# fp8 rounding in the second stage: a scaled magnitude from ScalarE, and two instructions of VectorE in place of four

### Which function is being tuned?

```python
def quant_dequant_act_1x128(x):            # rows: one scale for 128 values of a row
    amax = jnp.max(jnp.abs(xb), axis=-1, keepdims=True)
    safe = jnp.maximum(amax, ACT_EPS)
    q = (xb * (FP8_MAX / safe)).astype(jnp.float8_e4m3fn)
    return (q.astype(jnp.float32) * (safe / FP8_MAX)).reshape(E, M, K)
def quant_dequant_weight_128x128(w):       # contexts: one scale for a block of 128 x 128
    ...
    q = (wb * (FP8_MAX / safe)).astype(jnp.float8_e4m3fn)
...
x = x + einsum('emk,enk->emn', xq, wq)     # xq: rows of layernorm(x), wq: ctx_2048, both rounded
x = x + ffn0(_layernorm(x))                # silu(x Wg * gs) * (x Wu * us), times Wd, 1408 hidden
x = x + attention(_layernorm(x), ctx_2048, mask)
x = x + hadamard_ffn(_layernorm(x))        # 2048 hidden, ternary weights
```

### What was edited?

For tiles 2 to 15 and contexts 1 to 3, ScalarE writes one more array after it has scaled the values: their magnitude times 2^20 - 1. VectorE no longer makes the power of two. It takes the larger of the magnitude and a floor, and adds it to the value in the same instruction, then does the same again with a subtraction. The start stage (tiles 0 and 1, context 0) is as it was. The magnitudes of rows lie in the two arrays that held the power and the grid; those of a context part overwrite its unscaled values, where the grid was. In the order of work, the grids are taken out of VectorE's `b_group`, and each `a_magnitude` or `context_magnitude` stands behind its scaling in ScalarE's.

```diff
+E4M3_SPLIT = 2.0 ** 20 - 1.0
+E4M3_FLOOR = 1.5 * 2.0 ** 14
...
+        a_abs = [a_pow, a_grid]
...
+            def context_magnitude(e, b):
+                act.wait_ge(c_scaled, 4 * e + b + 1)
+                nc.scalar.activation(ctxT[:, e % 2, b, :], wdq[:, e % 2, b, :], ACT.Abs, scale=E4M3_SPLIT).then_inc(c_abs, 1)
...
+            def a_magnitude(j):
+                u = j % 2
+                act.wait_ge(a_v_r, 4 * j + 4)
+                if j < 4:
+                    act.wait_ge(a_round, rounded(1))
+                nc.scalar.activation(a_abs[u], a_v[u], ACT.Abs, scale=E4M3_SPLIT).then_inc(a_abs_r, 1)
...
@@ ScalarE, b_group
                 if more:
                     a_scale(n1)
+                    a_magnitude(n1)
...
                 if odd and following < B:
                     context_scaled(following, 0)
+                    context_magnitude(following, 0)
...
                 if odd and following < B:
                     context_scaled(following, 1)
                     context_scaled(following, 2)
+                    context_magnitude(following, 1)
+                    context_magnitude(following, 2)
                 if n0 + 2 < NT:
                     a_scale(n0 + 2)
+                    a_magnitude(n0 + 2)
                 if sums[g] + 2 < sums[g + 1]:
                     weight_sums(sums[g] + 2)
                 if odd and following < B:
                     context_scaled(following, 3)
+                    context_magnitude(following, 3)
...
@@ VectorE
             def context_rounding(e, b):
...
-                dve.wait_ge(c_grid, 8 * e + 2 * b + 2)
-                V.tensor_tensor(w, w, grid, ALU.add).then_inc(c_round, 1)
+                dve.wait_ge(c_abs, 4 * (e - 1) + b + 1)
+                V.scalar_tensor_tensor(w, grid, E4M3_FLOOR, w, ALU.max, ALU.add).then_inc(c_round, 1)
                 dve.wait_ge(c_round, rounds_by(e, b) - 1)
-                V.tensor_tensor(w, w, grid, ALU.subtract).then_inc(c_round, 1)
+                V.scalar_tensor_tensor(w, grid, E4M3_FLOOR, w, ALU.max, ALU.subtract, reverse1=True).then_inc(c_round, 1)
...
             def a_rounding(j):
...
-                dve.wait_ge(a_round, n + 2)
-                V.tensor_tensor(a_t, a_v[u], a_grid, ALU.add).then_inc(a_round, 1)
+                dve.wait_ge(a_abs_r, j - 1)
+                dve.wait_ge(a_round, rounded(j - 1))
+                V.scalar_tensor_tensor(a_t, a_abs[u], E4M3_FLOOR, a_v[u], ALU.max, ALU.add).then_inc(a_round, 1)
...
-                V.tensor_tensor(a_q[u] if j < 2 else a_qh[u], a_t, a_grid, ALU.subtract).then_inc(a_round, 1)
+                V.scalar_tensor_tensor(a_qh[u], a_abs[u], E4M3_FLOOR, a_t, ALU.max, ALU.subtract, reverse1=True).then_inc(a_round, 1)
...
@@ VectorE, b_group
                 if not odd and e < B and g:
-                    context_grid(e, 0)
-                if more:
-                    a_grids(n0)
-                if not odd and e < B and g:
                     context_rounding(e, 0)
-                    context_grid(e, 1)
...
                     a_parts(n0, 0)
-                    a_grids(n1)
                 b_hidden(g, 5)
                 if more:
                     a_rounding(n1)
                 b_hidden(g, 6)
...
-                if g == 0:
-                    context_grid(1, 0)
```

More of the change, by code:

```diff
@@ L174, in fused_blocks @@
         c_round = sem("c_round")
+        c_abs = sem("c_magnitudes")
         gu_in, dn_in = sem("gate_up_in"), sem("down_in")
@@ L208, in fused_blocks @@
         a_part = sem("a_part_added")
+        a_abs_r = sem("a_magnitudes")
         a_back_r = sem("a_back_scales")
@@ L243, in tiles, with rounded @@
                 body(k, k % 2)
+        def rounded(j):
+            return 4 * j + 4 if j < 2 else 2 * j + 6
         def rounds_by(e, b):
@@ L343, in a_turn @@
                 u = j % 2
-                sp.wait_ge(a_round, 4 * j + 4)
+                sp.wait_ge(a_round, rounded(j))
                 sp.wait_ge(a_mm, j - 1)
@@ L609, in a_scale @@
                 act.wait_ge(a_smalls, 3 * j + 3)
-                wait(act, a_round, 4 * j - 4)
+                wait(act, a_round, rounded(j - 2) if j >= 2 else 0)
                 for b in range(KD):
@@ L613, in a_scale @@
                                          scale=a_sm[:, u, 2, b:b + 1]).then_inc(a_v_r, 1)
+            def a_magnitude(j):
[4 more added lines that the diff above has]
+                nc.scalar.activation(a_abs[u], a_v[u], ACT.Abs, scale=E4M3_SPLIT).then_inc(a_abs_r, 1)
             def a_back(j):
                 u = j % 2
-                act.wait_ge(a_round, 4 * j + 4)
+                act.wait_ge(a_round, rounded(j))
                 act.wait_ge(a_back_r, j + 1)
@@ L715, in b_group @@
                     context_scaled(1, 0)
+                    context_magnitude(1, 0)
                 b_silu(g, 6)
@@ L722, in b_group @@
                     context_scaled(1, 1)
+                    context_magnitude(1, 1)
                 b_silu(g, 7)
@@ L725, in b_group @@
                     context_scaled(1, 2)
+                    context_magnitude(1, 2)
                 b_high(g, 6)
@@ L747, in b_group @@
                     context_scaled(1, 3)
+                    context_magnitude(1, 3)
                 if odd and following < B:
                     context_scaled(following, 0)
+                    context_magnitude(following, 0)
                 b_high(g, 10)
@@ L787, in _ @@
             a_scale(2)
+            a_magnitude(2)
             act.wait_ge(row_in, 64)
@@ L1071, in context_scales, with context_grid @@
                 V.tensor_scalar(crel[:, e, :], csd[:, e, :], ctop[:, e, 1:2], None, ALU.mult).then_inc(c_rel, 1)
-            def context_grid(e, b):
-                w, grid = wdq[:, e % 2, b, :], ctxT[:, e % 2, b, :]
-                dve.wait_ge(c_scaled, 4 * e + b + 1)
+            def context_grid(b):
+                w, grid = wdq[:, 0, b, :], ctxT[:, 0, b, :]
+                dve.wait_ge(c_scaled, b + 1)
                 V.tensor_scalar(grid.bitcast(i32), w.bitcast(i32), EXPONENT, None, ALU.bitwise_and).then_inc(c_grid, 1)
-                dve.wait_ge(c_grid, 8 * e + 2 * b + 1)
+                dve.wait_ge(c_grid, 2 * b + 1)
                 V.tensor_scalar(grid, grid, E4M3_LEAST, ROUND_E4M3, ALU.max, ALU.mult).then_inc(c_grid, 1)
@@ L1081, in context_rounding @@
                 w, grid = wdq[:, e % 2, b, :], ctxT[:, e % 2, b, :]
-                dve.wait_ge(c_grid, 8 * e + 2 * b + 2)
-                V.tensor_tensor(w, w, grid, ALU.add).then_inc(c_round, 1)
+                if e == 0:
+                    dve.wait_ge(c_grid, 2 * b + 2)
+                    V.tensor_tensor(w, w, grid, ALU.add).then_inc(c_round, 1)
+                    dve.wait_ge(c_round, rounds_by(e, b) - 1)
+                    V.tensor_tensor(w, w, grid, ALU.subtract).then_inc(c_round, 1)
+                    return
+                dve.wait_ge(c_abs, 4 * (e - 1) + b + 1)
+                V.scalar_tensor_tensor(w, grid, E4M3_FLOOR, w, ALU.max, ALU.add).then_inc(c_round, 1)
                 dve.wait_ge(c_round, rounds_by(e, b) - 1)
-                V.tensor_tensor(w, w, grid, ALU.subtract).then_inc(c_round, 1)
+                V.scalar_tensor_tensor(w, grid, E4M3_FLOOR, w, ALU.max, ALU.subtract, reverse1=True).then_inc(c_round, 1)
             def a_stats(j):
@@ L1121, in a_grids @@
                 dve.wait_ge(a_v_r, 4 * j + 4)
-                wait(dve, a_round, n)
+                wait(dve, a_round, rounded(j - 1) if j else 0)
                 V.tensor_scalar(a_pow.bitcast(i32), a_v[u].bitcast(i32), EXPONENT, None, ALU.bitwise_and).then_inc(a_round, 1)
@@ L1128, in a_rounding @@
                 u, n = j % 2, 4 * j
-                dve.wait_ge(a_round, n + 2)
-                V.tensor_tensor(a_t, a_v[u], a_grid, ALU.add).then_inc(a_round, 1)
-                dve.wait_ge(a_round, n + 3)
+                if j < 2:
+                    dve.wait_ge(a_round, n + 2)
+                    V.tensor_tensor(a_t, a_v[u], a_grid, ALU.add).then_inc(a_round, 1)
+                    dve.wait_ge(a_round, n + 3)
+                    wait(dve, a_xdq_r, 4 * j - 4)
+                    V.tensor_tensor(a_q[u], a_t, a_grid, ALU.subtract).then_inc(a_round, 1)
+                    return
+                dve.wait_ge(a_abs_r, j - 1)
+                dve.wait_ge(a_round, rounded(j - 1))
+                V.scalar_tensor_tensor(a_t, a_abs[u], E4M3_FLOOR, a_v[u], ALU.max, ALU.add).then_inc(a_round, 1)
+                dve.wait_ge(a_round, rounded(j) - 1)
                 if j >= 4:
@@ L1134, in a_rounding @@
                 else:
-                    wait(dve, a_xdq_r, 4 * j - 4)
-                V.tensor_tensor(a_q[u] if j < 2 else a_qh[u], a_t, a_grid, ALU.subtract).then_inc(a_round, 1)
+                    dve.wait_ge(a_xdq_r, 4 * j - 4)
+                V.scalar_tensor_tensor(a_qh[u], a_abs[u], E4M3_FLOOR, a_t, ALU.max, ALU.subtract, reverse1=True).then_inc(a_round, 1)
             def a_residual(j):
@@ L1194, in _ @@
```

(17 more changed lines are left out.)

### What does the profiler show before the change?

How to read it: one execution, slowest core, us unless ns; L and a number is a source line. 1 busy time by engine, 2 the same in 40 slices (tenths; PEclk the granted TensorE clock), 3 DMA queues, 4 the chain that set the end, 5 groups by cost and what they waited for, 6 DMA issues and landing times.

```text
span 708.7 us, 12364 instructions
## 1 busy us (share of the span) xinstructions
PE 646.4 (91%) x4055; PEld 375.1 (53%) x4086; DVE 585.3 (83%) x1331; ACT 471.2 (66%) x965; POOL 363.6 (51%) x277
## 2 busy tenths in 40 slices
PE   1689799999999999998999999897999999999996
PEld 0266466757675766663444444453545555545543
DVE  6989899999999889357989874777888888888875
ACT  3746467766776656377878742576778888778734
POOL 2022131313232323057867630069899999899970
PEclk9999999999999999999999999999999999999999
DMA  8981324343431332707999950344666755665611
GB/s 201 236 295 23 75 63 116 78 119 84 102 97 39 97 84 62 240 27 203 259 306 287 242 105 18 72 84 69 113 107 128 132 115 104 141 125 115 110 58 45
DMA packets 173194, 88.21 MB, mean 124 GB/s; under 512 B 150610, under 2 KB 152658, under 8 KB 172116
## 3 DMA queue, kind: packets, MB, share of 16 engines
q1 hardware_dynamic: 167252, 71.94, 45.5%
q10 hardware_dynamic: 3408, 11.27, 4.9%
q0 software_dynamic: 2480, 4.33, 3.4%
HBM read 51.20 MB, written 4.19 MB: 78 GB/s over the span
## 4 chain that ended last, share of the span: by engine, by line
PE 32%; DVE 31%; ACT 13%; issue 12%; POOL 7%; DMA 4%; DVEq 0%; POOLq 0%; ACTq 0%; SPq 0%
PE ps L1741 7%; PE ps L1836 6%; PE ps L1818 6%; PE ps L1756 4%; DVE y_sm L1564 4%; DMA arena<-arena 3%; PE ps L1894 3%; DVE X L1150 3%; DVE arena L1241 2%; POOL arena L563 2%; POOL arena L564 2%; DVE ps L1524 2%; ACT arena L931 2%; PE ps L1693 2%; ACT arena L914 2%
## 5 line engine op out<-in xcount | busy, mean ns | idle before, releaser
L1741 PE MATMUL ps<-arena 128*128 128x256 f16 x1408 | 161.2, 274 | 10.7 <-DVE arena L1241 5.5
L1741 PEld LDWEIGHTS ps<-arena 128*128 128x128 f16 x1408 | 136.3, 98 | 36.9 <-DVE arena L1241 8.9
L491 POOL TENSOR_TENSOR arena<-arena 128x256 f16<-128x256 f32 x88 | 57.7, 675 | 181.9 <-ACT arena L666 181.5
L1894 PE MATMUL ps<-arena 128*128 128x512 bf16 x486 | 115.8, 380 | 7.5 <-ACT arena L883 4.0
L563 POOL TENSOR_TENSOR arena<-arena 128x1024 f32<-128x1024 f32 x44 | 103.8, 2359 | 31.8 <-DVE arena L1538 28.5
L564 POOL TENSOR_TENSOR arena<-arena 128x1024 f32<-128x1024 f32 x44 | 104.0, 2363 | 0.0
L1894 PEld LDWEIGHTS ps<-arena 128*128 128x128 bf16 x512 | 47.9, 98 | 65.2 <-DVE arena L1530 7.7
L1756 PE MATMUL ps<-arena 128*128 128x512 f16 x352 | 78.6, 379 | 3.5 <-POOL arena L491 3.4
L659 ACT ACTIVATE arena<-ps,gs 128x256 f32<-128x256 f32 x88 | 40.7, 466 | 51.8 <-PE ps L1741 51.8
L1836 PE MATMUL ps<-arena 128*128 128x512 f16 x256 | 57.7, 379 | 4.0 <-DVE arena L1497 2.8
L1966 PE MATMUL ps<-arena 128*128 128x512 bf16 x251 | 59.1, 379 | 2.0 <-ACT arena L961 1.8
(11 more groups left out here) (167 smaller groups left out, 1189.2 us busy)
## 6 DMA issues: line engine op xcount, KB each, us to landing
arena<-in_ctx_t SPq DMA_DIRECT2D x5, 1024.0 KB, 6.4
arena<-in_wg_t SPq DMA_DIRECT2D x16, 256.0 KB, 3.9
arena<-in_wu_t SPq DMA_DIRECT2D x16, 256.0 KB, 4.6
arena<-in_wd_t SPq DMA_DIRECT2D x16, 256.0 KB, 5.3
arena<-in_wu_t ACTq DMA_DIRECT2D x4, 1024.0 KB, 6.2
arena<-in_wd_t ACTq DMA_DIRECT2D x4, 1024.0 KB, 6.5
out_x<-X SPq DMA_DIRECT2D x16, 256.0 KB, 2.5
X<-in_x SPq DMA_DIRECT2D x3, 1024.0 KB, 13.5
```

Of the source, the lines that this page charges most:

```text
L491: nc.gpsimd.tensor_tensor(hl[:, c, at:at + 2 * P], b_h[n % 4], hh[:, c, at:at + 2 * P], ALU.subtract).then_inc(b_hl_r, 1)
L1741: last = M(bank(n % 2)[:, 2 * P * i:2 * P * i + 2 * P], W[:, b, c * P:c * P + P], part[:, b, at:at + 2 * P], start=(b == 0 and part is xhT ...
L1894: last = M(bank(2 * (n % 2) + i), d_qT[u][:, b, :], W[:, b, D * n:D * n + D], start=(b == 0), stop=(b == KD - 1))
```

### What were the times without the change?

| | before |
|---|---|
| median of 3 runs | 711.0 us (706.18 to 711.53) |
| profiled execution, its own time | 710.6 us |
| profiled execution, span of the trace | 708.7 us |
| granted TensorE clock, mean | 0.995 of full speed |
| busy over the span: TensorE, VectorE, ScalarE | 646.4, 585.3, 471.2 us |
| busy in 60 to 80 us: TensorE, VectorE, ScalarE | 16.48, 17.70, 12.70 of 20 us |
| busy in 80 to 100 us | 16.99, 19.54, 12.98 of 20 us |
| busy in 160 to 180 us | 19.02, 19.36, 13.26 of 20 us |
| busy in 180 to 200 us | 19.68, 18.61, 14.22 of 20 us |
| busy in 280 to 300 us | 20.00, 9.27, 8.18 of 20 us |

### What was expected?

It took TensorE and VectorE as both nearly full in the second stage, with the end moving only by TensorE's returned idle time. Sum: 711 - 3 - 2 + 2 = 708, then 707.5 us for a shorter chain; range 700 to 713 us.

### Faster or slower?

Change in run time: +0.52%.

The kernel after the change takes 715.5 us (median of 20 runs), the kernel before 712.0 us (median of 20 runs made beside them): a ratio of 1.0052 with a 95% interval of 1.003 to 1.0074. It is slower by 0.5%, about 3.7 us by this ratio. The profiled execution took 714.1 us, its span is 712.2 us and its mean granted clock 0.993 of full speed.

What follows compares the result with a forecast made beforehand.

Steps and rivals of the forecast that it cites:

- Two engines are nearly full, and the end moves by what TensorE's idle time gives back: Second stage, 160 to 180 us: TensorE busy 19.02 of 20 us, VectorE 19.36; only TensorE's returned idle time moves the end.
- VectorE's saving of 0.72 us for a rounding: Each rounding on VectorE falls from 2.22 to 1.50 us; about 19 us less work over 14 row tiles and 12 context parts.
- The price of 748 ns: Time assumed for each of the two new VectorE rounding instructions, which replace two of about 681 ns.
- 3 us gained in the first group: Start of the second stage: six of 26 roundings take 4.3 us less on a full VectorE; 3 us counted as gained.
- 2 us gained in the later groups: Later groups of the second stage: perhaps 2 us back of TensorE's 4.8 us wait for VectorE's hidden products.
- A loss of 2 us, at the ends of the two odd groups that scale a context: Four magnitudes lengthen ScalarE's closed run before the silu by about 2.4 us; about 1 us each reaches TensorE.
- the way to the slower side: ScalarE's in-order queue holds up silus in every group, about 0.9 us more in each of seven groups, giving 714 us.
- 0.5 us for the shorter chain from the scaled row to the transposing DMA: Shorter chain from scaled row to transposing DMA takes the sum from 708 to 707.5 us.
- its likeliest case: Whole kernel at 707.5 us; chance 0.66 for a time within 1% of before.
- the remark that ScalarE has room on average: ScalarE gains 26 instructions, 16 us in all, and has room: 14.22 busy of 20 us at the most loaded slice named.

### Why was the prediction wrong?

The prediction was 707.5 us in a range of 700 to 713 us, as a gain of 5 us (3 us in the first group, 2 us later, out of less work on VectorE) and another 0.5 us for a shorter chain to the transposing DMA, against a loss of 2 us (out of more work on ScalarE). The kernel takes 715.5 us and is slower by 0.5%. The main cause is the 26 magnitudes on ScalarE: ScalarE works off one list in a fixed order, so the silus behind a magnitude come later, and with them VectorE's hidden products and TensorE's chunks. With the magnitudes left out, and VectorE's two-instruction rounding kept, the kernel took 708.5 us against 711.6 us before, and the second stage 275.0 us where the full change takes 283.4 and the kernel before 280.8. With them added to the kernel before, and nothing taken from VectorE, it took 719.9 us and the stage 286.5. Once VectorE is relieved, which gives 5.8 us of the stage, the magnitudes cost 8.4 us of it (5.7 us beside VectorE's old work), and the change is what is left, 2.6 us of loss. The stage, from the first gate chunk to the first attention scores on TensorE, was read in one execution of each kernel.

- *Two engines are nearly full, and the end moves by what TensorE's idle time gives back.* This held. VectorE lost 18.1 us of work, 585.3 to 567.2, and what came back in the stage, with ScalarE left as it was, was 5.8 us. The expected gain, 5 us, had the right size for that case, though not in the places named.
- *VectorE's saving of 0.72 us for a rounding.* The size was near, by two errors that nearly cancel. The price of 748 ns was that of an instruction of this kind which reads PSUM and takes its scalar from a buffer; with its tensors in SBUF it took 681 to 700 ns, so the two new instructions take what the two before did and the extra 0.13 us is not there. Against that the two dropped ones, 0.85 us by their lengths, overlap with their neighbours: in the fifth group they moved the next instruction by 0.80 us (201.48 to 202.28). In all VectorE's busy time fell by 18.1 us, where about 19 were expected. The Trainium skill, in "VectorE: DVE Perf Modes", section "The TRN2 errata — SBUF-src ops pay a fixed extra latency per instruction", gives 691 ns for an fp32 addition of two tensors of 512 elements; the trace agrees within 2%, with 681 and 684 ns for the additions of the kernel before and 692 ns for its subtractions, and the three-operand form has the same time here.
- *3 us gained in the first group, because VectorE is full there.* This failed. From the start of the first group to the start of the third, TensorE took 77.2 us before and 77.2 us after. With the magnitudes left out it took 75.3 us, so even then the gain was 1.9 us: a busy VectorE did not mean that TensorE waited for all of it.
- *2 us gained in the later groups.* This failed too, as the next point tells.
- *A loss of 2 us, at the ends of the two odd groups that scale a context.* This is the step that failed most: the cost of the magnitudes was worked out for two places and put at nothing in all others, and it is 8.4 us in all. In the two places the net loss was near. ScalarE's closed run at the end of the fourth group got 2.4 us longer, as forecast, and from the last chunk of the second or fourth group to the third chunk of the next TensorE took 15.2 us before and 16.5 us after: 1.3 us more in each, 2.6 us together, where 2 were expected. Without the magnitudes it is 14.7 us, so they cost 1.8 us in each. But they cost still more in the middle of the groups, where the sum had only gain and the cost stood as the way to the slower side alone. From the start of the sixth chunk to the start of the tenth, summed over the first seven groups, TensorE took 70.0 us before, 66.2 us with VectorE's relief alone and 70.8 us with the change: 3.8 us gained and 4.6 us lost.
- *0.5 us for the shorter chain from the scaled row to the transposing DMA.* It did not reach TensorE. In the fifth group the transpose went out 4.35 us after the start of the scaling before and 4.17 us after, and TensorE began the row's product 6.85 and 6.83 us after that start.

How a row magnitude eats the gain can be read in the middle of the fifth group, one of seven such places. ScalarE, VectorE and TensorE before the change (start, us; in brackets the idle time before and its releaser):

```profile
199.75 1.28 ACT L612 ACTIVATE arena<-arena,a_sm 128x128 f32<-128x128 f32 x4 [1.04 <-DVE a_sm L1110]
...
201.48 0.42 DVE L1123 TENSOR_SCALAR arena<-arena 128x512 int32<-128x512 int32 x1
201.93 0.43 DVE L1125 TENSOR_SCALAR arena<-arena 128x512 f32<-128x512 f32 x1
202.28 0.48 DVE L1241 SCALAR_TENSOR_TENSOR arena<-ps,us,arena 128x256 f32<-128x256 f32 x1
...
202.81 3.45 PE L1741 MATMUL ps<-arena 128*128 128x256 f16 x30 [0.76 <-DVE arena L1241]
```

The sixth silu started at 200.93 us and was done; the hidden product (L1241) stood behind the two grid instructions, and TensorE waited 0.76 us. After the change, ScalarE, VectorE and TensorE:

```profile
202.55 1.28 ACT L625 ACTIVATE arena<-arena,a_sm 128x128 f32<-128x128 f32 x4 [1.04 <-DVE a_sm L1147]
203.86 0.63 ACT L633 ACTIVATE arena<-arena 128x512 f32<-128x512 f32 x1
204.40 0.46 ACT L679 ACTIVATE arena<-ps,gs 128x256 f32<-128x256 f32 x1
...
204.89 0.48 DVE L1286 SCALAR_TENSOR_TENSOR arena<-ps,us,arena 128x256 f32<-128x256 f32 x1 [0.52 <-ACT arena L679]
...
207.08 0.48 DVE L1286 SCALAR_TENSOR_TENSOR arena<-ps,us,arena 128x256 f32<-128x256 f32 x1 [0.38 <-ACT arena L679]
...
205.43 1.92 PE L1769 MATMUL ps<-arena 128*128 128x256 f16 x16 [0.57 <-DVE arena L1286]
207.62 1.59 PE L1769 MATMUL ps<-arena 128*128 128x256 f16 x13 [0.27 <-DVE arena L1286]
```

The grids are gone and VectorE waits, but the scaling (L625) could only start once VectorE had the tile's scales, and scaling, magnitude (L633) and silu (L679) now stand in one line. Before, TensorE's stall ended 3.06 us after the start of the scaling (199.75 to 202.81), and the next chunk began at 4.82 us without a stall. After, the stall ended at 2.88 us (202.55 to 205.43), but a second one followed, and the next chunk began at 5.07 us (207.62). The limit passed from VectorE to ScalarE. From the start of the sixth chunk to the start of the tenth TensorE took 9.94 us before and 9.91 us after, so the gain was nothing. Without the magnitude the same place reads:

```profile
195.14 1.28 ACT L633 ACTIVATE arena<-arena,a_sm 128x128 f32<-128x128 f32 x4 [1.04 <-DVE a_sm L1153]
196.33 0.45 ACT L683 ACTIVATE arena<-ps,gs 128x256 f32<-128x256 f32 x1
...
196.88 0.48 DVE L1297 SCALAR_TENSOR_TENSOR arena<-ps,us,arena 128x256 f32<-128x256 f32 x1
...
199.55 1.92 PE L1797 MATMUL ps<-arena 128*128 128x256 f16 x16 [0.22 <-DVE arena L1297]
```

One stall of 0.22 us, which ended 4.41 us after the start of the scaling; from the sixth chunk to the tenth it is 9.24 us.

The contexts add a second way, by GpSimd. Kernel after, end of the fourth group: ScalarE, GpSimd, VectorE and the transposing DMA's queue.

```profile
182.05 0.63 ACT L610 ACTIVATE arena<-arena 128x512 f32<-128x512 f32 x1
182.59 0.40 ACT L686 ACTIVATE arena<-arena 128x256 f16<-128x256 f32 x1
...
183.06 0.68 POOL L500 TENSOR_TENSOR arena<-arena 128x256 f16<-128x256 f32 x1 [0.74 <-ACT arena L686]
183.69 0.55 POOL L476 TENSOR_TENSOR rstd_a<-ve_a,mhalf 128x1 f32<-128x1 f32 x1
...
184.70 0.55 DVE L1076 TENSOR_SCALAR arena<-X,mv_a,rstd_a 128x512 f32<-128x512 f32 x1 [1.81 <-POOL rstd_a L476]
...
186.41 0.69 DVE L1223 TENSOR_TENSOR arena<-arena 128x512 f16<-128x512 f32 x1
...
187.13 1.19 SPq L363 DMA_TRANSPOSE arena<-arena  x1
```

The context magnitude (L610) stands ahead of the last high part of the group (L686); GpSimd's low part and, behind it, its root for the next tile wait for that, VectorE's normalisation for the root, and the low part of the feed-forward's rows (L1223) stands behind the normalisation. Its transpose went out at 187.13 us; in the kernel before it went out at 184.60 us:

```profile
184.60 1.19 SPq L354 DMA_TRANSPOSE arena<-arena  x1
```

Of these 2.53 us, 1.5 us are the delay with which the stretch began (the rows' normalisation on ScalarE stood at 176.29 us before and at 177.80 after), and 1 us is new. TensorE began the fifth group with a gap of 0.76 us which the kernel before did not have. That this chain is the cause of the gap is read from the order of the trace; no run moved this magnitude alone.

The way to the slower side that the prediction named, silus held up by about 0.9 us in each of seven groups for 714 us, was nearer to what happened than its likeliest case: in the middle of the seven groups the magnitudes cost 4.6 us, where it had 6.3. The likeliest case left this out with the remark that ScalarE has room on average, busy for 14.22 of 20 us at most; the share of busy time was no measure of it.

What the runs do not settle is how the loss divides between rows and contexts. With rows alone changed the kernel took 715.6 us and the stage 281.5, with contexts alone 713.5 us and the stage 282.4, and much of the extra time of the first lay behind the stage. The stretch from the last chunk of the second or fourth group to the third chunk of the next, 15.2 us before and 16.5 us with the full change, took 15.0 us with rows alone and 15.9 us with contexts alone. Nor do they settle how much of the cost hangs on the magnitudes' place in ScalarE's order. With one row magnitude of each group behind the next silu, but still ahead of the one after, the stage took 284.1 us. With nine context magnitudes behind silus as well it took 282.2 us, 1.2 us less than the full change, and the kernel 713.1 us against 712.7 us before; of that the start of the third group came back wholly, the start of the fifth hardly. So for the contexts the place is part of the cost, and no place was tried that takes the row magnitudes out of the closed run of work.

### What carries over to other kernels?

Work moved from a full engine to one with a lower share of busy time is not free: ask, at every place where it lands, whether the work ahead of it and behind it runs without a gap and whether the other engines wait for what comes behind. Where the receiving engine starts such a run on a signal from the relieved one, an instruction that takes up 0.54 us can be paid in full by the next product (in the fifth group TensorE's eighth chunk came 2.88 us after the scaling with the magnitude and 2.27 us without it), and here 26 of them cost 8.4 us of the stage against 5.8 us gained. Price both halves of such a move by themselves, the relief alone and the load alone, before putting them together.

### What did the runs show of the hardware?

An fp32 instruction of VectorE with two tensors and a constant took the time of one with two tensors, 681 to 700 ns for 512 elements a partition, and 748 ns where one tensor came from PSUM and the scalar from a buffer; no run tells these two apart. A magnitude of 128x512 on ScalarE lasts 0.63 us and moves the next instruction by 0.54 us (188.98 to 189.52 us). No table load stood between silus and magnitudes in the second stage: after the change ScalarE's loads lie at 36.2 and 324.9 us, ahead of the stage and behind it, as in the kernel before (35.9 and 322.0 us). This agrees with the Trainium skill, "ScalarE: Activation LUTs", section "Table sets: the hidden batching unit": cheap functions such as the magnitude and the copy are in every set.

The later stages, equal in all kernels, took 387.2 us from the first scores to the end before the change and 393.7 us in the execution with rows alone changed, with a granted clock of 0.94 against 1.00 between 320 and 400 us. That is more than the half per cent by which the change is slower, so the length of the changed stage in the trace was a needed second instrument here; it is one execution for each kernel.
